# Storing the Fourier coefficients twice, raw and scaled, in a two-layer convolution kernel

### Which function is being tuned?

```python
# x: (32, 16, 256, 256) float32
def gn(v, G=8, eps=1e-5):                      # group norm without affine part, 2 channels a group
    g = v.reshape(B, G, C // G, H, W)
    m = g.mean(axis=(2, 3, 4), keepdims=True); s = g.var(axis=(2, 3, 4), keepdims=True)
    return ((g - m) / sqrt(s + eps)).reshape(v.shape)

# layer 0: each sample has its own 3x3 kernel, a softmax mixture of 4
x = x + conv3x3_per_sample(gn(x), einsum('bk,koihw->boihw', attn(gn(x)), weight))

# layer 1: spectral layer with poles
alpha = fft2(gn(x))
A = 1 / (omega1[:, None, None, None] - poles1[None]); Bm = 1 / (omega2[:, None, None, None] - poles2[None])
S = einsum('ikpq,oikp,xikq->oxik', residue, A, Bm)
r1 = einsum('biox,oxik->bkox', alpha, S)                      # "mixing": one 16x16 matrix per wave number
D = einsum('bikpx,xikq->bikpq', einsum('biox,oikp->bikpx', alpha, A), Bm)
r2 = einsum('bikpq,ikpq->bkpq', D, residue)
x1 = ifft2(r1).real
x2 = einsum('kbiqz,biqx->kizx', einsum('kbpq,bipz->kbiqz', r2, exp(poles1 * ty)), exp(poles2 * tx)).real
x = x + x1 + x2 / W / H
```

### What does the change do?

- `coef` is stored raw as before. Then GpSimd, when the sample's poles are done and the raw stores have landed, multiplies the coefficients in place by `rv` (two instructions of 128 partitions by 4096 elements a sample), and four more transfers store them to a second tensor, `spec`. The next sample's first `wave_x` waits for these stores (`v_stored`) in place of the raw ones.
- In the mixing phase `V` is loaded from `spec`, 1 MB a unit; `normal` is gone from GpSimd, and `high` and the subtraction of `low` are two instructions each. The four bands of a group stand back to back.
- In the wave phase the lags are larger, the sum of the statistics comes later, the square root comes at the last `wave_y`, the second half of the input splits moves from behind `wave_y` to behind `wave_x` and `pole_y`, the first `pole_y` begins with the columns that don't need the corrected one, and the loads of a sample's first two chunks are issued earlier.

```diff
--- before.py
+++ after.py
@@ -476,8 +476,8 @@
...
 NGR = len(GROUPS)
-LAG_Y, LAG_E, LAG_M = 4, 9, 10
-SUM_AT = NG
+LAG_Y, LAG_E, LAG_M = 6, 13, 14
+SUM_AT = NG + LAG_Y - 1
 STAT_ROWS = (0, GROUPS[4][1] * RO, H)
...
@@ -625,9 +626,9 @@
...
+            load(1, 0, 2)
+
             def body(n, s, last):
-                if not last:
-                    load(n + 1, 0, 2)
                 sp.wait_ge(rr_ok, n + 1)
...
@@ -638,13 +639,21 @@
...
                         sp.dma_start(places[t][h], Cv(s)[:, t, :, P * h:P * (h + 1)]).then_inc(c_stored, 16)
+                if not isinstance(n, int) or n + 2 < B:
+                    load(n + 2, 0, 2)
+                for t in range(2):
+                    sp.wait_ge(v_scaled, 2 * n + t + 1)
+                    for h in range(2):
+                        dst = io["spec"][h, t * P:(t + 1) * P, :, bass.ds(n, 1), :].rearrange("p i o k -> p (i o) k")
+                        sp.dma_start(dst, Cv(s)[:, t, :, P * h:P * (h + 1)]).then_inc(v_stored, 16)
...
             sp.wait_ge(rr_stored, 16 + 16 * (B + 1))
-            sp.wait_ge(c_stored, 64 + 64 * B)
+            sp.wait_ge(c_stored, 64 * B)
+            sp.wait_ge(v_stored, 64 + 64 * B)
...
@@ -691,7 +700,7 @@
...
                     if g == 0:
-                        dve.wait_ge(c_stored, 64 * n + 64)
+                        dve.wait_ge(v_stored, 64 * n + 64)
                     slot = (s + q) % 2
...
@@ -765,7 +774,8 @@
...
                 dve.reciprocal(r2[:], sm[:, 6]).then_inc(scale_ok, 1)
-                dve.tensor_copy(keep["std2"][:, bass.ds(n, 1), :], sm[:, 6:7])
+                lk(dve.tensor_scalar(sm[:, 0], sm[:, 6], 1.0 / H_SCALE, None, ALU.mult))
+                dve.reciprocal(rv[:], sm[:, 0])
                 if not last:
...
@@ -821,6 +831,11 @@
...
                         rest(n + 1, c)
+                pool.wait_ge(g_ok, n + 2)
+                pool.wait_ge(c_stored, 64 * n + 64)
+                for t in range(2):
+                    v = Cv(s)[:, t].rearrange("p (g i) k -> p g (i k)", g=NG)
+                    pool.tensor_tensor(v, v, rv[:].rearrange("p (g o) -> p g o", o=1).broadcast_to([P, NG, 2 * 256]), ALU.mult).then_inc(v_scaled, 1)
...
@@ -882,12 +897,12 @@
...
                         f = FILL[kind, g, h]
-                        if g == 0:
-                            pe.wait_ge(col_ok, n + 1)
                         pe.wait_ge(c_emptied, FILLS * n + 2 + FILL["wave_y", g, 1] + 1)
                         pe.wait_ge(c_emptied, FILLS * n + f + 1)
-                        for i in range(2):
-                            for tx in range(2):
+                        for tx in (1, 0):
+                            if g == 0 and tx == 0:
+                                pe.wait_ge(col_ok, n + 1)
+                            for i in range(2):
                                 for t in range(2):
...
@@ -953,11 +968,13 @@
...
                         half(n, s, NGR + g, 512)
+                        if not last and (kind, g, h) in NORM_AFTER:
+                            norm(n + 1, *divmod(NORM_AFTER.index((kind, g, h)), 2))
                     if kind not in ("wave_y", "pole_y"):
...
                     if kind == "wave_y":
-                        if (g, h) == (NG - 3, 0):
+                        if (g, h) == (NG - 1, 1):
                             act.wait_ge(var_ok, n + 1)
...
@@ -984,10 +1001,11 @@
...
-NORM_AFTER = tuple(("rows", q, 0) for q in range(3, 7)) + tuple(("wave_y", g, 1) for g in range(NG))
+NORM_AFTER = tuple(("rows", q, 0) for q in range(3, 7)) + tuple(
+    (kind, g, 0) for kind, steps in (("wave_x", (1, 2, 5, 6)), ("pole_y", (0, 1, 3, 4))) for g in steps)
 assert len(NORM_AFTER) == 2 * len(CHUNKS) and all(3 + 2 * c >= chunk_end(c) - 1 for c in range(2))
 PRE_LINKS = 6
-DVE_LINKS = 27
+DVE_LINKS = 28
...
@@ -1214,13 +1229,14 @@
...
-        def spectrum(g, s, u, x):
-
-            return half_block(g, s, u, x).rearrange("p n (k e) -> p k n e", e=2)
-
-        def plane(t):
-
-            return t.rearrange("p q c m -> p (q c m)")
+        def spectrum(u, x, f):
+
+            a = 32 * x + 16 * f
+            return V[u % 2][:, :, a:a + 16].rearrange("p n (k e) -> p k n e", e=2)
+
+        def pairs(t):
+
+            return t.rearrange("p c (k n e) -> p (c k) n e", n=B, e=2)
...
@@ -1235,12 +1251,27 @@
...
+            def load_values(g, u):
+                src = io["spec"][u // 2].rearrange("(g r) i b k -> g (r i) b k", r=KG)[bass.ds(g, 1)].rearrange("o p b k -> (o p) b k")
+                a = 64 * (u % 2)
+                sp.dma_start(V[u % 2][:], src[:, :, a:a + 64]).then_inc(v_in[u % 2], 16)
+
+            load_values(0, 0)
+            load_values(0, 1)
             load(0, 0, 0)
             load(0, 0, 1)
+            sp.wait_ge(h_low, 2)
+            load_values(0, 2)
             load(1, 1, 0)
...
             def body(g, s, last):
-                for h in range(2):
+                for u in range(NU):
+                    if not last or u == 0:
+                        sp.wait_ge(h_low, 2 * (NU * g + u) + 4)
+                        load_values(g + (u + 3) // NU, (u + 3) % NU)
+                    if u % 2 == 0:
+                        continue
+                    h = u // 2
                     dst = rows(g, h)
...
@@ -1293,9 +1324,11 @@
...
                 dve.wait_ge(h_high, X + 1)
-                dve.tensor_tensor(plane(hl[:, 1, 1]), V[x][:], plane(hl[:, 0, 1]), ALU.subtract).then_inc(h_low, 1)
+                for f in range(2):
+                    ins = dve.tensor_tensor(pairs(hl[:, 1, f, 1:3]), spectrum(u, x, f), pairs(hl[:, 0, f, 1:3]), ALU.subtract)
+                ins.then_inc(h_low, 1)
                 dve.wait_ge(h_low, X + 1)
-                dve.tensor_scalar(hl[:, :, 0, :, 0], hl[:, :, 1, :, 1], -1.0, None, ALU.mult).then_inc(h_ok, 1)
+                dve.tensor_scalar(hl[:, :, :, 0], hl[:, :, :, 2], -1.0, None, ALU.mult).then_inc(h_ok, 1)
...
@@ -1314,6 +1347,8 @@
...
                     dve.wait_ge(lifted, g + 1)
+                if u % 2 == 0 and f == 0:
+                    dve.wait_ge(d_in[2 * s + u // 2], loaded(g, s))
                 w = half_block(g, s, u, f // 2)[:, :, 16 * (f % 2):16 * (f % 2) + 16]
...
@@ -1348,9 +1383,11 @@
...
                 X = 2 * (NU * g + u) + x
-                act.wait_ge(v_ok, X + 1)
+                act.wait_ge(v_in[u % 2], 32 * g + 16 * (u // 2) + 16)
                 act.wait_ge(mixed, 4 * (NU * g + u) + 2 * x + 2)
-                act.activation(plane(high_low[x][:, 0, 1]), V[x][:], ACT.Identity).then_inc(h_high, 1)
+                for f in range(2):
+                    ins = act.activation(pairs(high_low[x][:, 0, f, 1:3]), spectrum(u, x, f), ACT.Identity)
+                ins.then_inc(h_high, 1)
...
@@ -1410,14 +1447,6 @@
...
-            def normal(g, s, u, x):
-
-                if u % 2 == 0 and x == 0:
-                    pool.wait_ge(d_in[2 * s + u // 2], loaded(g, s))
-                pool.wait_ge(s_spread, 2 * (NU * g + u) + x + 3)
-                by = rstd[:].rearrange("p (a n b) -> p a n b", a=1, b=1).broadcast_to([P, 16, B, 2])
-                pool.tensor_tensor(V[x][:].rearrange("p (k n e) -> p k n e", n=B, e=2), spectrum(g, s, u, x), by, ALU.mult).then_inc(v_ok, 1)
-
             for part in range(2):
...
@@ -1425,7 +1454,6 @@
...
                     for x in range(2):
-                        normal(g, s, u, x)
                         if u < 2 and not last:
...
@@ -1470,7 +1498,7 @@
...
                     acc = psX[:, f].rearrange("p (c b n) -> p c b n", c=2, b=HEADS)
-                    moving = [(hl[:, r, 1, f % 2], hl[:, r, :, f % 2, 0]) for r in range(2)]
+                    moving = [(hl[:, r, f % 2, 1:3], hl[:, r, f % 2, 0:2]) for r in range(2)]
                     column = lambda m, b: m.rearrange("p c (k n e) -> p c k n e", n=B, e=2)[:, :, b // 2, :, b % 2]
...
@@ -1763,6 +1790,7 @@
...
     args.append(nc.dram_tensor("coef", (2, 256, C, B, P), F32).ap())
+    args.append(nc.dram_tensor("spec", (2, 256, C, B, P), F32).ap())
     args.append(nc.dram_tensor("rbd", (B + 1, P, P), F32).ap())
```

More of the change, by code:

```diff
@@ L557, in wave_phase @@
         sm = sb("sm", [P, 8, NG])
-        r2, zc = sb("r2", [P, NG]), sb("zc", [P, C])
+        r2, rv, zc = sb("r2", [P, NG]), sb("rv", [P, NG]), sb("zc", [P, C])
         psV = ctx.enter_context(nc.psum_tensor("psV", [P, 2, 2, 512], F32))
@@ L574, in wave_phase @@
         m_filled, m_used, g_ok, r_done, rr_ok, rr_stored, c_stored = (sem(s) for s in ("m_filled", "m_used", "g_ok", "r_done", "rr_ok", "rr_stored", "c_stored"))
+        v_scaled, v_stored = sem("v_scaled"), sem("v_stored")
         block = ctx.enter_context(nc.Block())
@@ L914, in _ @@
             act.sem_inc(c_emptied, 2)
-            act.sem_inc(c_stored, 64)
+            act.sem_inc(v_stored, 64)
             def norm(n, c, part):
@@ L1037, in pole_sums, with mixing_tables @@
             link(dve.scalar_tensor_tensor(out=out, in0=t[5], scalar=m1, in1=t[4], op0=ALU.mult, op1=ALU.subtract))
```

(18 more changed lines are left out.)

### What did one profiled run look like?

One profiled execution on the slowest core, in us unless ns is written; L12 is line 12 of the kernel. 1 busy time (PEld: TensorE's weight loads), 2 busy tenths in 40 slices (PEclk: granted clock), 3 DMA queues, 4 the chain that ended last, 5 costly groups with the idle time before them and its releaser, 6 DMA issues. The chain is left out here.

```text
span 7619.1 us, 203737 instructions
## 1 busy us (share of the span) xinstructions
PE 5910.6 (78%) x84496; PEld 5152.8 (68%) x84496; DVE 5217.5 (68%) x8747; ACT 3417.7 (45%) x4761; POOL 1808.6 (24%) x675
## 2 busy tenths in 40 slices
PE   0018888888888888888832777787778499999999
PEld 0017778777777777777732666676667488888888
DVE  8946555555655565555589999999999555555555
ACT  0014444445444444444412676677677333333333
POOL 4712211212212222112102445445444000000000
PEclk9989999999999999999976999999999799999999
DMA  8745455554555555555401443343343355666654
GB/s 349 319 94 108 83 95 98 99 100 90 87 100 103 94 105 87 91 98 103 86 24 59 155 157 142 150 157 146 146 157 146 112 166 166 174 174 172 172 168 143
DMA packets 925164, 1004.58 MB, mean 132 GB/s; under 512 B 65071, under 2 KB 903343, under 8 KB 903471
## 3 DMA queue, kind: packets, MB, share of 16 engines
q1 hardware_dynamic: 924334, 992.40, 49.5%
HBM read 587.44 MB, written 404.82 MB: 130 GB/s over the span
## 5 line engine op out<-in xcount | busy, mean ns | idle before, releaser
L809 POOL TENSOR_TENSOR X<-raw_x,X 128x2048 f16<-128x2048 f32 x192 | 686.2, 3574 | 2617.3 <-ACT raw_x L933 2617.3
L850 PE MATMUL psV<-ws,X 128*128 128x96 f16 x24768 | 1099.7, 208 | 199.9 <-issue 89.0
L850 PEld LDWEIGHTS psV<-ws,X 128*128 128x128 f16 x24768 | 1090.2, 99 | 208.2 <-issue 96.1
L1485 PEld LDWEIGHTS psX<-HL,SB 128*128 128x128 f16 x24384 | 792.5, 100 | 339.4 <-issue 311.7
L1485 PE MATMUL psX<-HL,SB 128*128 128x64 f16 x24384 | 820.2, 196 | 225.2 <-DVE SB L1305 182.8
L945 ACT ACTIVATE halves<-psV 128x480 f32<-128x480 f32 (+2 forms) x544 | 312.7, 575 | 1124.7 <-PE psV L850 800.2
L1419 POOL TENSOR_TENSOR V<-D,rstd 128x1024 f32<-128x1024 f32 x256 | 556.7, 2175 | 908.8 <-DVE SB L1305 908.8
L719 DVE TENSOR_TENSOR U<-psV,halves 128x480 f32<-128x480 f32 (+1 forms) x576 | 503.5, 964 | 389.1 <-ACT halves L945 389.1
L1696 PEld LDWEIGHTS psB<-inv,Zr 128*128 128x128 f32 x4096 | 618.1, 191 | 52.6
L1451 PE MATMUL psG<-T,bd 128*128 128x64 f16 x12288 | 421.7, 198 | 276.5 <-DVE bd L1287 152.2
L1696 PE MATMUL psB<-inv,Zr 128*128 128x128 f32 x4096 | 622.1, 274 | 0.0
(11 more groups left out here) (283 smaller groups left out, 9903.2 us busy)
## 6 DMA issues: line engine op xcount, KB each, us to landing
raw_x<-in_x SPq DMA_DIRECT2D x1248, 128.0 KB, 5.1
x_in<-in_x SPq DMA_DIRECT2D x32, 4096.0 KB, 12.4
coef<-U SPq DMA_DIRECT2D x128, 1024.0 KB, 9.2
D<-coef SPq DMA_DIRECT2D x64, 2048.0 KB, 12.9
coef<-D SPq DMA_DIRECT2D x64, 2048.0 KB, 8.2
G<-coef SPq DMA_DIRECT2D x128, 1024.0 KB, 10.7
out<-O SPq DMA_DIRECT2D x128, 1024.0 KB, 4.4
raw_x<-in_x SPq DMA_DIRECT2D x160, 48.0 KB, 2.1
```

The costliest lines, as they stand in the source:

```text
L809: pool.tensor_tensor(Xs[1][:, j0:j1, 1:W + 1], raw_x[:, c % 2, 0:j1 - j0], Xs[0][:, j0:j1, 1:W + 1], ALU.subtract).then_inc(normed, 1)
L850: mm = pe.matmul(out[:, (j - j0) * NO:(j - j0 + 1) * NO], Xs[xr][:, j, h * P + dx:h * P + dx + P], ws[wr][:, dx], start=(t + dx == 0), sto ...
L1485: mm = pe.matmul(acc[:, :, b], S[:, p, 2 * (HEADS * (f % 2) + b) + q], column(moving[r][q], b), start=(q + t == 0), stop=(q + t == 3))
```

### How long did it take before?

| What | Before |
|---|---|
| median of three runs | 7615.78 us |
| the profiled execution's own time | 7621.01 us |
| its span in the trace | 7619.1 us |
| wave phase, 348 to 3800 us: busy PE, DVE, ACT, POOL | 2803.72, 2029.21, 1542.82, 718.34 us |
| same stretch: granted clock, DMA share, GB/s | 0.94, 0.53, 98 |
| mixing phase, 4050 to 5780 us: busy PE, DVE, ACT, POOL | 1311.91, 1625.69, 1168.64, 840.64 us |
| same stretch: granted clock, DMA share, GB/s | 0.92, 0.38, 145 |
| one store of 1024 KB of `coef<-U`, issue to landing | 9.2 us |
| one load of 2048 KB of `D<-coef`, issue to landing | 12.9 us |

### What was predicted before the run?

It took TensorE to set the pace in the wave phase and VectorE in the mixing phase. Wave phase 190 us gained, its end 30 us lost, mixing phase 100 us gained: 7616 - 190 + 30 - 100, about 7350 us, range 7230 to 7510.

### Faster or slower?

The kernel now needs 2.6% less time.

The kernel after the change takes 7420.58 us (median of three runs, 7395.98 to 7425.83). Against 7615.78 us before, the ratio is 0.9735 with a 95% interval of 0.9699 to 0.9772: faster by 2.6%.

What follows compares the result with a forecast made beforehand.

Steps and rivals of the forecast that it cites:

- TensorE's waits in the wave phase: Wave phase, each sample: 7.35 + 2.09 us of waiting and about 2.5 us of slow clock go, some 9 us gained.
- The square root: Wave phase: placed later, it still costs 2.5 us a sample, taken off the gain from waits and clock.
- GpSimd's product in the rows: Wave phase: two products of about 8.7 us a sample hold VectorE's copy of `cur`, taken as 3 us; net 6 us gained.
- The end of the wave phase: After the last sample: its product and stores, which nothing hides, cost some 30 us.
- The mixing phase: Mixing phase: it is VectorE's, 1625.69 us busy of 1730, and the change gains 100 us there.
- the low parts: Mixing phase: without `normal`, 0.5 us gained in each of 256 halves, about 130 us, less 20 us for split instructions.
- the 10 us for the loads: Mixing phase: extra loads, 1 MB in 256-byte pieces a unit, bring transfers near their limit, so the gain counted is 100 us.
- the missing one for the bands: Mixing phase: the prediction said the bands still block VectorE, but gave this no size.

### Why was the prediction right, and where it was wrong?

The main cause of the measured 2.6% is the new order of the wave phase. With the order alone, and neither second copy nor new mixing phase, the kernel took 7345.45 us against 7605.55 us of the kernel before on the same chip (ratio 0.9652), which is faster than the full change (7420.58 us, ratio 0.9735).

- **TensorE's waits in the wave phase: right, but for one term.** The prediction said that TensorE loses 7.35 us a sample waiting for VectorE's statistics, 2.09 us ahead of the first pole product and some 2.5 us by a lower clock, that the square root, now later, still costs 2.5 us, and that the later sum so gives back 9 us net. In the traces the waits are 230.7 and 59.2 us over the phase and both are gone; the transform products in that place take 61.7 us less (552.5 to 490.8 us). The order alone shortened the phase from 3390.1 to 3118.7 us, 8.5 us a sample. The square root costs TensorE nothing that shows: the products behind it wait 0.1 us in the whole phase. What takes some 2.5 us a sample back is mostly longer waits and busy time of the convolution and of the first transform step, so this term has the right size by luck. Ahead of the wait of 7.35 us the granted clock was 1.00; behind it it was 0.50 for 3 us and 0.64 for the next 4, and the products took about 800 ns each; without the wait it stays at 1.00 and they take 480 ns. The Trainium skill, page "TensorE: Matmul & The Clock Gate", Part 1, says that the array's clock falls from 2.4 to 1.2 GHz when it has been idle and returns after it has been busy; these stretches agree.
- **GpSimd's product in the rows: right in kind, too dear in size.** The second copy needs two products on GpSimd a sample, which scale the coefficients. The prediction took 8.7 us for each, and 3 us a sample for VectorE's copy of eleven parameters (`cur`) that they hold, and so 6 us net for the wave phase. A product takes 7.0 us. The copy lasted 1.67 us on average where it was 0.2 us: 3.0 to 4.7 us in about every second sample, when it came in the middle of a product, and 0.17 us in the others, when it came just ahead of it. All of the second copy cost the phase 42 us (3118.7 to 3160.7), 1.3 us a sample. In the convolution TensorE's waits for VectorE grew by 30 us (60.7 to 91.1 us), and its gaps put down to issue, that is, to no wait that the profile shows, by 33 us (120.9 to 153.9 us). The Trainium skill, "GPSIMD Engine Reference", Key points, says that GpSimd shares its SBUF interfaces with VectorE, with contention for instructions in a two-port mode or with two SBUF inputs. For two SBUF inputs the trace of the changed kernel agrees: VectorE's sum `part<-part,prod` took 2.33 us when it began while GpSimd was in an instruction, and 1.23 us with GpSimd idle. The copy and a statistics instruction with one input were held too, and no row here shows in which mode they ran. The two instructions of a row group, with an input in PSUM, took 1.81 to 1.91 us together, with GpSimd at work or idle.
- **The end of the wave phase: nearly right.** 30 us were given for the last sample's product and stores; the stretch between the phases grew by 17.9 us.
- **The mixing phase: wrong.** The prediction took the phase as VectorE's, so that VectorE's saved time shortens it: 110 us net from the low parts, less 10 us for the new loads, and nothing for the bands, the four pieces that GpSimd builds for the next group. The step that failed is that time saved on VectorE is time saved in the phase; the terms that were mis-sized are the 10 us for the loads and the missing one for the bands. VectorE's time did fall, by 163 us (1693.07 to 1530.53 us busy). The low parts gave 108 us of it, as forecast; 147 us came from the instruction behind them, which writes a negated copy (280.8 to 134.1 us), and 82 us were lost in the table copies (520.1 to 602.2 us), and neither was in the sum. The phase fell by 11.6 us. Two things hold it now, and they hide each other. With the 1 MB loads of scaled values cut to 32 KB the phase took 1734.7 us, with GpSimd's bands left out 1761.1 us, and with both 1602.9 us, against 1776.1 us. So the loads cost 158 us where the bands are out of the way, and the bands 132 us where the loads are. The four bands, which now stand back to back, stop VectorE's table copies for some 5 us a group (7.09 us where 2.07 are needed), and TensorE with them. The loads lengthen TensorE's gaps put down to issue: 327.9 us with the loads and no bands, 225.2 us without the loads, with products 56 us longer at a granted clock of 0.91 in place of 0.94. The prediction named both (the bands still block VectorE, and the pieces of 256 bytes bring the transfers near their limit), but the sizes were far off.
- **The place of the bands: worth 144 us to VectorE and little to the phase.** With each band held behind VectorE's table copies as before the change, VectorE was busy 1386.21 us in place of 1530.53 us and TensorE waited for no copy; but its gaps put down to issue grew from 219.9 to 325.3 us. The phase took 1755.6 us, and the kernel 7387.08 us, ratio 0.9709 (0.9680 to 0.9738).

The sum came out inside the range since the errors partly cancel: in the traces the mixing phase gave 88 us less than forecast, the wave phase 39 us and its end 12 us more, and the measured median lies 27 us above the profiled execution (7393.5 us). The 39 us of the wave phase are themselves two errors: the product and its stores cost 42 us where 96 were given, and the order gave 271 us where 288 were.

What the gaps are, the transfer packets show. Instructions come by a queue of their own, and of 515 gaps over 1 us that six kernels had in the mixing phase, 511 end 1 to 2 us behind the landing of one of its packets, as a moment taken at random does in about one case of five: TensorE waits there for its own instructions. With the loads such gaps are more in number (116 against 90). How the loads make the instructions late was not shown. The packets themselves hardly became slower: the queue took 1.3% of the engines' time in the mixing phase before and after. A kernel with the same bytes in larger pieces was not run, and neither was one with small loads and the bands held.

### What carries over to other kernels?

When the engine that is busy 95% of a phase gets relief, first add up the second engine's time and its gaps: TensorE's 1422.61 us of work and 150.4 us of gaps made 1573 us of 1788, so with the gaps as they were some 215 us were the most to be had however much was taken off VectorE. Then price what the relief brings in with it. Test suspected blockers together as well as alone, for two that take turns each look harmless when removed alone (41 and 15 us, together 173). An engine's busy time, and not only the length of the phase, tells whether an edit took a blocker away: with the bands held, VectorE's fell by 144 us where the phase moved by 20. A chain of small instructions that everything waits for is best moved behind other work in the static order: the new order, in which this was done, gave 271 us, while storing the data twice gave 9 us in one phase (1784.8 to 1776.1 us) and cost 42 and 18 us around it. Without the second copy the kernel was faster: 7345.45 us against 7420.58 us.

### What did the runs show that was not expected?

The loads of scaled values, 1 MB a unit in pieces of 256 bytes, raised the share of the transfers' time in the mixing phase from 37.0% to 76.1%. The rows give packets, MB and the share of the 16 engines' time, before and after:

```profile
q1 hardware_dynamic: 17712, 257.96, 37.0%
q1 hardware_dynamic: 535968, 392.18, 76.1%
```

Before, 258 MB took 37.0% of 1788 us, or 662 us, which is about 390 GB/s. After, 392 MB took 76.1% of 1776 us, or 1352 us; if the old part still took 662 us, the added 134 MB took 690 us, about 190 GB/s. This is an estimate: the old transfers may have slowed too, as a store of `coef<-D` landed in 12.1 us and not in 8.2 us. The Trainium skill, "DMA: Bandwidth & Descriptors", Why small descriptors are slow (HBM only), gives a fixed overhead for each packet, 27% at 256 bytes. The direction agrees, and the loss estimated here, half, is larger. A single load still landed in 7.2 us.

Writing the mixing loop over four groups in place of two halved VectorE's wait for the first product of a group (105.5 to 45.4 us) and left the phase as long as it was (1774.7 us).
